# Layer 3's gate, candidate and gated difference kept in their PSUM banks, and a slightly different split of blocks in a fused four-layer graph network

## The edit

ACT writes the tanh of the z gate and the tanh of the candidate over their own inputs in PSUM, instead of into the SBUF tensors `tz` and `cand`. DVE reads them there, and writes the gated difference over the candidate, instead of into `gated`. The tensors `tz`, `cand` and `gated` are gone. The planner's POOL_BLOCK goes from 4.75 to 4.6. In each turn from the third on, the split (DVE with its summed blocks, POOL, ACT) goes from 400, 194, 334 blocks to 398, 198, 332.

```diff
-VECTOR_BLOCK, VECTOR_START, SCALAR_BLOCK, POOL_BLOCK, POOL_START, VECTOR_SUMMED, POOL_SIGNED = 2.67, 0.69, 3.57, 4.75, 0.1, 3.92, 5.43
+VECTOR_BLOCK, VECTOR_START, SCALAR_BLOCK, POOL_BLOCK, POOL_START, VECTOR_SUMMED, POOL_SIGNED = 2.67, 0.69, 3.57, 4.6, 0.1, 3.92, 5.43
...
-                        dve.tensor_tensor(diff[:, cols_], cand[:, cols_], h3T[:, cols_], ALU.subtract).then_inc(diff_ready, 1)
+                        dve.tensor_tensor(diff[:, cols_], messages[:, cols_], h3T[:, cols_], ALU.subtract).then_inc(diff_ready, 1)
...
-                        dve.scalar_tensor_tensor(gated[:, cols_], tz[:, cols_], 1.0, diff[:, cols_], ALU.add,
+                        dve.scalar_tensor_tensor(messages[:, cols_], gates[:, cols_], 1.0, diff[:, cols_], ALU.add,
                                                  ALU.mult).then_inc(gated_ready, 1)
...
-                        dve.scalar_tensor_tensor(h3T[:, cols_], gated[:, cols_], 0.5, h3T[:, cols_], ALU.mult,
+                        dve.scalar_tensor_tensor(h3T[:, cols_], messages[:, cols_], 0.5, h3T[:, cols_], ALU.mult,
                                                  ALU.add).then_inc(state_ready, 1)
...
-                        act.activation(tz[:, cols_], gates[:, cols_], ACT.Tanh, bias=bias3[:, 0:1], scale=0.5).then_inc(tz_ready, 1)
+                        act.activation(gates[:, cols_], gates[:, cols_], ACT.Tanh, bias=bias3[:, 0:1], scale=0.5).then_inc(tz_ready, 1)
...
-                        act.activation(cand[:, cols_], messages[:, cols_], ACT.Tanh, bias=bias3[:, 2:3]).then_inc(cand_ready, 1)
+                        act.activation(messages[:, cols_], messages[:, cols_], ACT.Tanh, bias=bias3[:, 2:3]).then_inc(cand_ready, 1)
```

More of the change, by code:

```diff
@@ L427, in gnn_stack @@
         tr = sb("tr", [P, 2 * N])
-        tz = sb("tz", [P, 2 * N])
         rh = sb("rh", [P, 2 * N])
-        cand = sb("cand", [P, 2 * N])
         diff = sb("diff", [P, 2 * N])
-        gated = sb("gated", [P, 2 * N])
         S = [bank("S0"), bank("S1")]
@@ L885, in layer3 @@
                     return
-                for cols_, blocks_, _, gates, step, _ in layer3_parts(pair, s):
+                for cols_, blocks_, messages, gates, step, _ in layer3_parts(pair, s):
                     if p == L3["update"]:
```

## What the kernel has to compute

```python
# layer 0, the costly part
pre = s1[:, :, None, :] + s2[:, None, :, :] + b_lin
h = jnp.where(pre >= 0, pre, 0.2 * pre)
e = jnp.einsum('bije,e->bij', h, a) + adj
...
# layer 3, five times
m = jnp.einsum('nm,bmd->bnd', adj, h); av = concat([m, m])
z = sigmoid(av @ w3_w.T + w3_b + h @ u3_w.T + u3_b)
r = sigmoid(av @ w4_w.T + w4_b + h @ u3_w.T + u3_b)
hv = tanh(av @ w5_w.T + w5_b + (r * h @ u5_w.T + u5_b))
h = (1.0 - z) * h + z * hv
```

## Where the time went without the edit

| | value |
|---|---|
| median of 3 runs | 5411.73 us (5403.53 to 5414.17) |
| profiled execution, its own time | 5412.65 us |
| its span in the trace | 5410.9 us |
| PE busy | 5288.8 us (98%) |
| DVE busy | 5225.0 us (97%) |
| ACT busy | 5143.4 us (95%) |
| POOL busy | 5080.7 us (94%) |
| mean granted TensorE clock | 0.996 of full speed |

### One profiled run, no edit

The page is one execution under the profiler, slowest core; times in us unless marked ns, Lnnn a source line. Parts: engine busy times, 40 slices in busy tenths (PEclk is TensorE's granted clock), DMA queues, the critical chain, the costliest instruction groups (busy, mean ns, idle before and its releaser), DMA issues.

```text
span 5410.9 us, 115261 instructions
## 1 busy us (share of the span) xinstructions
PE 5288.8 (98%) x37702; PEld 2060.9 (38%) x37702; DVE 5225.0 (97%) x10763; ACT 5143.4 (95%) x13517; POOL 5080.7 (94%) x9752
## 2 busy tenths in 40 slices
PE   8999999999999999999999999999999999999997
PEld 2333333333333333333334333333333333333334
DVE  9999999999999999999999999999999999999993
ACT  8999999999999999999999999999999999999993
POOL 8899999999999999999999999999999999999990
PEclk9999999999999999999999999999999999999998
DMA  0000000000000000000000000000000000000000
GB/s 15 3 4 7 7 6 3 6 7 7 6 7 3 6 7 7 6 3 6 7 7 6 7 3 6 7 7 6 3 6 7 7 6 7 3 6 7 7 5 6
DMA packets 44381, 34.00 MB, mean 6 GB/s; under 512 B 4752, under 2 KB 39696, under 8 KB 43792
## 3 DMA queue, kind: packets, MB, share of 16 engines
q1 hardware_dynamic: 43792, 26.63, 1.6%
HBM read 9.84 MB, written 8.39 MB: 3 GB/s over the span
## 4 chain that ended last, share of the span: by engine, by line
PE 52%; ACT 26%; DVE 20%; issue 2%; DMA 0%; POOL 0%; SPq 0%; DVEq 0%; POOLq 0%
PE S L1163 29%; ACT ring L956 20%; PE R L1108 9%; DVE ring L751 8%; PE S L1108 5%; DVE ring L742 4%; PE W L1108 3%; DVE ring L746 2%; PE R L1301 2%; PE V L1108 1%; ACT h L1006 1%; DVE rh L890 1%; DVE gated L898 1%; DVE diff L894 1%; DVE h3T L902 1%
## 5 line engine op out<-in xcount | busy, mean ns | idle before, releaser
L956 ACT ACTIVATE ring<-V,U_minus 128x256 f32<-128x256 f32 x10681 | 4338.4, 850 | 1.6 <-issue 1.6
L1163 PE MATMUL S<-ring,a_window 128*32 128x512 f32 x29888 | 3401.9, 596 | 51.0 <-DVE ring L746 21.4
L620 POOL TENSOR_SCALAR ring<-W,U 128x256 f32<-128x256 f32 x6362 | 3175.7, 518 | 12.1 <-ACT V L982 11.8
L751 DVE TENSOR_TENSOR ring<-U,W 128x512 f32<-128x512 f32 (+1 forms) x2884 | 2536.1, 903 | 7.3 <-ACT V L982 7.3
L1163 PEld LDWEIGHTS S<-ring,a_window 128*32 128x32 f32 x29888 | 886.5, 109 | 2294.5 <-issue 2052.1
L610 POOL TENSOR_SCALAR signed<-W_signed,U_ceiling,U_floor 128x256 f32<-128x256 f32 x2880 | 1699.6, 594 | 6.3
L742 DVE SCALAR_TENSOR_TENSOR ring<-W,U,signed 128x256 f32<-128x256 f32 x2880 | 1193.8, 471 | 0.0
L746 DVE TENSOR_TENSOR ring<-U,W 128x256 f32<-128x256 f32 x1747 | 711.4, 409 | 0.0
L1108 PE MATMUL R<-mT,W 128*128 128x512 f32 (+1 forms) x640 | 334.9, 605 | 16.3 <-ACT mT L1068 16.3
L1108 PE MATMUL R<-AT,h 128*128 128x256 f32 x1264 | 311.9, 390 | 2.1 <-ACT h L1080 2.1
L582 POOL TENSOR_TENSOR rstd<-var,minus_half 128x4 f32<-128x4 f32 (+1 forms) x160 | 144.0, 900 | 141.2 <-DVE var L813 125.6
(11 more groups left out here) (185 smaller groups left out, 4512.9 us busy)
## 6 DMA issues: line engine op xcount, KB each, us to landing
X<-in_x SPq DMA_DIRECT2D x64, 128.0 KB, 2.1
X_held<-X SPq DMA_DIRECT2D x32, 256.0 KB, 2.3
out<-OUT SPq DMA_DIRECT2D x64, 128.0 KB, 1.9
edge<-in_L_gnn_w_w SPq DMA_DIRECT2D x3, 128.0 KB, 2.2
A<-in_adj SPq DMA_DIRECT2D x1, 256.0 KB, 2.7
Wn<-in_L_gnn_Wn SPq DMA_DIRECT2D x1, 128.0 KB, 2.9
Wm<-in_L_gnn_Wm SPq DMA_DIRECT2D x1, 128.0 KB, 3.0
weight<-in_L_gnn_u_w SPq DMA_DIRECT2D x2, 64.0 KB, 2.2
```

Of the source, the lines that this page charges most:

```text
L620: last = gp.tensor_scalar(ring[:, place, g, half * N:(half + 1) * N], W[:, y, c], LARGEST, U[:, y, c, i:i + 1], ALU.min, ALU.max)
L751: piece = dve.tensor_tensor(ring[:, place, g:g + groups].rearrange("p g (h j) -> p g h j", h=NB), u.unsqueeze(3).to_broadcast([P, groups, ...
L956: last = act.activation(ring[:, place, g, half * N:(half + 1) * N], W_scalar[y][:, c * N:(c + 1) * N], ACT.Relu, bias=U_minus[:, y, c, i:i ...
L1163: last = pe.matmul(S[y][g * ROWS:(g + 1) * ROWS, :], a_window[:, c, ROWS - 1 - row:2 * ROWS - 1 - row], ring[:, place, g], start=False, st ...
```

## Timing with the edit

The edit hardly moved the run time (-0.31%).

The changed kernel took 5394.3 us (median of 7 runs, 5391.02 to 5398.17), against 5413.56 us before in the same comparison (5403.53 to 5416.12). The ratio is 0.9969, with a 95% interval of 0.9959 to 0.9979: 0.3% faster. The profiled execution has a span of 5395.7 us and a mean granted clock of 0.996, as before.

What follows compares the result with a forecast made beforehand. It took DVE, the last producer before PE, as the bound. DVE loses some 65 us, but with POOL's added work and PE leaving only about 120 us, a third, about 22 us, gives 5390 us, range 5352 to 5420 us.

Steps and rivals of the forecast that it cites:

- DVE's forecast saving: On DVE, the three passes and the new constant together: some 65 us less, 46 us of it from the passes.
- DVE is the producer that comes last, and only its time is worth much here: Ahead of PE: PE waits for DVE, 182.7 us before the ring's matmuls and 65.3 us before the transposes.
- The durations of the passes: DVE's three changed passes: 832 to 675, 786 to about 744, 837 to 744 ns; 292 ns, 156 times, 46 us.
- The new constant: POOL_BLOCK's split: two blocks a turn off DVE and two off ACT, some 20 us and 24 us less.
- 62 us more on it: POOL's ring blocks: four more a turn at 518 ns each, about 62 us; part won back if DVE's passes stalled POOL.
- The rival that did not come: POOL, 62 us heavier, comes last in many lots, passes no shorter: about 5432 us; slower by over 0.2% had 0.15.
- A third of it in the end: Whole kernel: of DVE's some 65 us a third is won, about 22 us, as POOL gains work and PE leaves little.

## Looking back

### Why the prediction was right in the time and wrong in the reason

**The time.** 5390 us was forecast and 5394.3 us measured, inside the range, and a gain was called the likeliest outcome. That the number came so close is partly luck. Most of DVE's forecast saving, 46 of 65 us, was to come from the three passes, which alone bought nothing measurable, and the gain came from the split, whose net effect had been counted low.

**The main cause.** The gain of 0.3% comes from the new split of the blocks between the engines and not from the passes on PSUM. With the new constant alone the kernel took 0.9968 of the time before (5393.6 us), with the three passes alone 0.9992 (5406.2 us), with both 0.9969. The split takes work off DVE and ACT together, which limit the kernel jointly; two blocks a turn taken off each by hand gave 0.9983, about half of the gain, and what gave the rest was not taken apart.

**The step that failed: "DVE is the producer that comes last, and only its time is worth much here".** The list of waits of the kernel before named DVE ahead of PE's ring matmuls with 182.7 us of idle weight loads, and ACT only here (total us, times, longest):

```profile
PE S L1163 <- ACT ring L956: 3.1, 1, 3.1
```

The prediction took this for a single bottleneck. It is not. ACT and DVE were both producers that came last, and nearly level: 5143 and 5225 us busy. The change in the busy time of each engine, against the kernel before:

| what was changed | DVE, us | ACT, us | POOL, us | time, ratio |
|---|---|---|---|---|
| passes only | -118 | +9 | -203 | 0.9992 |
| 4 ACT blocks a turn to POOL | -4 | -42 | +48 | 1.0002 |
| 4 DVE blocks a turn to POOL | -20 | 0 | +47 | 0.9994 |
| 2 ACT and 2 DVE blocks a turn to POOL | -14 | -22 | +45 | 0.9983 |
| split only | -50 | -13 | +85 | 0.9968 |
| passes, and a copy of 0.42 us a step on DVE | -25 | +9 | -204 | 1.0017 |
| passes and split (the change) | -97 | -23 | -171 | 0.9969 |
| passes, and 4 ACT blocks to POOL | -79 | -45 | -174 | 0.9949 |
| passes, and a larger move to POOL (POOL_BLOCK 4.4) | -136 | -53 | -40 | 0.9928 |

The rows in which one of the two keeps its work show no clear gain, however much the other lost. All rows in which both lost work are faster, and passes and ACT blocks together won 27 us where the two alone won 5 us and nothing. POOL does not fit the times: the change, with 171 us less on it, and the split alone, with 85 us more, took the same. With one of the two relieved the path moved to the other: in the chain that ended last, ACT's share rose from 26% to 43% with the passes alone and DVE's fell from 20% to 4%; with only ACT relieved, DVE's rose to 54% and ACT's fell to 6%.

The order in which the ring's lots were finished shows the same. Of the 3736 lots in the trace of the kernel before, ACT made its last block after the others in 2332, DVE in 1166 and POOL in 238. Not each of these held PE up, as PE often came later. PE took up 304 lots within 0.3 us of their last block, and that block was ACT's in 184 of them, DVE's in 120 and never POOL's. With the passes alone it was ACT's in 266 and DVE's in 78, and with ACT alone relieved ACT's in 76, DVE's in 254 and POOL's in 21. So the list of waits had hidden ACT's part.

That is also why the passes added nothing measurable to the split: DVE lost 50 us with the split alone and 97 us with both, ACT 13 and 23 us, and the kernel won 17 to 19 us either way. Between the rows the sizes do not follow from the busy times alone (the split with -50 and -13 won more than two and two blocks with -14 and -22); the split's other effects, wider pieces for DVE and other places in the turn, were not taken apart.

**The durations of the passes were mis-sized, on the low side.** The prediction took 292 ns off DVE in each step of layer 3, or 46 us in all, because two other passes with one PSUM and one SBUF operand had means of 675 and 744 ns. Measured were 683, 691 and 688 ns against 832, 786 and 837, which is 393 ns a step or 61 us. The 744 ns of the other pass were not the price of a scalar_tensor_tensor here. The new constant was booked at some 20 us of DVE; its plain ring blocks fell by 49 us. Two blocks a turn are 25 us of this; in addition more blocks are made four at a time.

**POOL was not made heavier but lighter.** The prediction booked 62 us more on it, and said that POOL might win part of this back if it stalled on DVE's passes over two SBUF tensors. It won back over three times the 62 us: 133 more ring blocks, yet 171 us less busy time. Its ring block has nearly the same median in both kernels (480 and 473 ns), and the mean fell from 518 to 479 ns, so most of the long ones went away: in a state stage of the kernel before a block took 0.90 us beside DVE's passes and 0.47 us after them. Page "SBUF — State Buffer" of the Trainium skill, section "Who interferes with whom", says that a DVE instruction with two SBUF inputs contends with a GpSimd instruction that reads SBUF, and that the order of issue decides which of them blocks. The trace agrees that both directions occur: POOL's blocks roughly doubled, and DVE's pass `rh`, the one that still reads two SBUF tensors, took between 0.69 and 1.97 us before. But this relief bought no time by itself: with the passes changed and a copy of 0.42 us in each step added to DVE, POOL stayed at 4877 us busy and the kernel took 1.0017 of the time before. POOL waited instead, on the variances that DVE computes for it for 245 us with the passes alone, where it was 126 us.

**The rival that did not come.** The prediction's way to a slower kernel was a POOL that is 62 us heavier and comes last, with passes no shorter than before. With the split alone this was built: the passes as before, POOL 85 us heavier, 96% busy and at 510 ns a block. The kernel was as fast as the changed one.

**"A third of it in the end", partly because PE's own matmuls leave only about 120 us.** The third was a guess that landed, but PE did not hold the time there. With POOL_BLOCK at 4.4 on top of the change the kernel took 0.9928 of the time before, another 23 us less. PE's busy time itself fell with the same 37702 matmuls, from 5292.5 to 5274.9 us, so its 98% hold some slack.

### What to carry to other kernels

Where a program splits work among several nearly level engines, one engine's saving may show up only if the others are relieved as well, as it did here. Change the instruction and the split together, and measure both parts alone, or the gain will be credited to the wrong one. A list of waits can name one producer where two are nearly level; before trusting it, count which producer finishes last, piece by piece, or relieve each alone. An engine that was not last, here POOL, can take work from those that were: moving more blocks to it gave another 23 us. Whether POOL's relief was needed for this is open, as the larger move was not run without the passes.

### What the runs showed of the hardware

An fp32 pass of 128x512 on DVE with one operand in PSUM took 683 to 691 ns on average in the changed kernel and never over 0.70 us, beside a busy POOL. With both operands in SBUF the same three passes took 786 to 837 ns on average, with `diff` at up to 1.24 us. The shortest took 0.67 us in either kernel, so the PSUM operand made a pass no slower at its shortest, and took the stretched ones away.

POOL's own 128x256 blocks lost most of their stalls. In the kernel before, the 652 ring blocks that ran beside one of layer 3's four passes for over 0.2 us had a median of 903 ns, and the other 5710 one of 479 ns; in the changed kernel the 566 that ran so beside one of the three changed passes had 472 ns. With the passes alone, for the same 6362 ring blocks and 2880 signed blocks, POOL was busy for 203 us less.
